# Two layers with scale, shift and layer norm on eight pairs of sequences: w_in loaded ahead of x of pair 2, and new orders of work on every engine

### Which function is being tuned?

```python
def _layer_norm(x, gamma, beta, eps=1e-05):
    mean = jnp.mean(x, axis=(-2, -1), keepdims=True)
    var = jnp.mean(jnp.square(x - mean), axis=(-2, -1), keepdims=True)
    return (x - mean) * jax.lax.rsqrt(var + eps) * gamma + beta

h = _noise_encoding(t, E)
h = jax.nn.silu(h @ W1 + b1)
h = h @ W2 + b2
scale = (h @ Wsc + bsc)[:, None, :]
shift = (h @ Wsh + bsh)[:, None, :]
out = jax.nn.silu(scale * _layer_norm(x, gamma, beta) + shift)
out = out @ W_in + b_in
out = jax.nn.silu(scale * _layer_norm(out, gamma, beta) + shift)
out = out @ W_out + b_out
return out + x
```

### What does the change do?

`w_in` (256 KB) is asked for ahead of x of pair 2 (512 KB) and no longer behind it. The lists of calls of TensorE, VectorE, ScalarE and GpSimd are put in another order, and the tables with them. The products of zeros are 24 and were 23, and lie in other gaps. The statistics products are 18 and were 17, since `var1` of pair 3 and `vars` of pair 0 no longer share one. One of the two sums of w_in stands ahead of the first silu, and the wait for `eps_set` ahead of it too. The arithmetic of each call is as before.

```diff
@@ sync: loads
             sp.dma_start(beta_sb[:], beta).then_inc(beta_in, 16)
+            sp.dma_start(win_sb[:], w_in).then_inc(win_in, 16)
             sp.dma_start(x_sb[:, 2], x[2]).then_inc(x_in[2], 16)
-            sp.dma_start(win_sb[:], w_in).then_inc(win_in, 16)
             sp.dma_start(x_sb[:, 3], x[3]).then_inc(x_in[3], 16)
@@ gpsimd
             weigh_gamma(0, 1)
+            power(1)
             pool.wait_ge(beta_in, 16)
             weigh_beta(0, 1)
-            power(1)
             centre1(1, 1)
...
@@ scalar
             copy_cond_rows()
+            act.wait_ge(eps_set, 1)
             copy_beta()
+            sum_w_in(1)
             act.wait_ge(cond_ready, 1)
             activate1(0, 0, 0)
             activate1(0, 0, 1)
             activate1(0, 1, 0)
             activate1(0, 1, 1)
+            activate1(1, 0, 0)
             sum_w_in(0)
-            activate1(1, 0, 0)
-            sum_w_in(1)
             activate1(1, 0, 1)
             activate1(1, 1, 0)
             activate1(1, 1, 1)
-            act.wait_ge(eps_set, 1)
+            square2(0, 0, 0)
             square2(0, 1, 0)
-            square2(0, 0, 0)
             square2(0, 1, 1)
             square2(0, 0, 1)
+            activate1(2, 0, 0)
+            activate1(2, 0, 1)
+            activate1(2, 1, 0)
+            square2(1, 0, 0)
+            activate1(2, 1, 1)
+            square2(1, 1, 0)
             square2(1, 0, 1)
-            activate1(2, 0, 0)
-            activate1(2, 1, 0)
-            activate1(2, 1, 1)
-            activate1(2, 0, 1)
-            square2(1, 0, 0)
-            square2(1, 1, 0)
             square2(1, 1, 1)
...
@@ vector
             encoding()
-            bn_stats1(0, 0)
             bn_stats1(0, 1)
             dve.wait_ge(eps_set, 1)
             aggregate1(0, 1)
+            bn_stats1(0, 0)
             aggregate1(0, 0)
+            negate_mean(0)
             deviation(0)
+            spread1(0, 1)
             spread1(0, 0)
-            centre_b_in()
-            spread1(0, 1)
-            negate_mean(0)
             weigh_gamma(0, 0, 0, 1)
             stats1_variance(0)
...
             negate_mean(1)
+            spread1(1, 0)
             spread1(1, 1)
             weigh_gamma(1, 0, 0, 2)
-            spread1(1, 0)
+            stats1_variance(1)
+            centre_b_in()
             weigh_beta(0, 0, 1, 1)
             weigh_beta(0, 0, 0, 1)
-            stats1_variance(1)
             add_b_cond()
+            weigh_beta(1, 0, 0, 2)
+            bn_stats1(2, 0)
             bn_stats1(2, 1)
-            bn_stats1(2, 0)
...
@@ tensor
             warm(8)
+            pe.wait_ge(consts_set, 2)
+            warm(3)
+            hidden1()
             mean_of_b_in()
-            warm(5)
-            hidden1()
-            pe.wait_ge(consts_set, 2)
             stats(0)
-            warm(1)
             hidden2_rows()
             stats(1)
+            warm(1)
             hidden2()
-            warm(5)
+            warm(6)
             stats(2)
             cond_rows_begin()
+            stats(3)
             cond_rows_end()
-            stats(3)
+            warm(2)
             conditioning()
-            warm(4)
+            warm(3)
             pe.wait_ge(win_in, 16)
+            warm(1)
             layer1_half(0, 1, 0, 0)
             layer1_half(0, 0, 0, 0)
+            layer1_half(0, 0, 0, 1)
             stats(4)
             layer1_half(0, 1, 0, 1)
-            layer1_half(0, 0, 0, 1)
             layer1_half(0, 1, 1, 0)
+            stats(5)
             layer1_half(0, 1, 1, 1)
             layer1_half(0, 0, 1, 0)
-            stats(5)
+            stats(6)
             layer1_half(0, 0, 1, 1)
-            stats(6)
             layer1(1, 0, 0)
+            stats(7)
+            layer1(1, 1, 0)
+            stats(8)
             layer1(1, 0, 1)
-            stats(7)
-            stats(8)
-            layer1(1, 1, 0)
+            stats(9)
             layer1(1, 1, 1)
...
```

More of the change, by code:

```diff
@@ L24 @@
 assert C == 2
-PRODUCTS = (('Y', 0, 1, 0, 2, 0), ('Y', 0, 0, 0, 2, 1), ('Y', 1, 0, 0, 2, 3), ('Y', 1, 1, 0, 2, 2), ('Y', 2, 1, 0, 2,
[6 rows of a table removed]
+PRODUCTS = (('Y', 0, 1, 0, 2, 0), ('Y', 0, 0, 0, 2, 1), ('Y', 1, 0, 0, 2, 2), ('Y', 1, 1, 0, 2, 3), ('Y', 2, 1, 0, 2,
[6 rows of a table added]
 ACCUMULATORS = 5
@@ L37 @@
 STATS = ((('mean1', 0),), (('var1', 0),), (('mean1', 1),), (('var1', 1),), (('mean1', 2),), (('var1', 2),), (('mean2',
[2 rows of a table removed]
[2 rows of a table added]
     ('mean2', 5)), (('mean2', 6), ('vars', 5)), (('vars', 6), ('mean2', 7)), (('vars', 7),))
[L41 to L52, removed]
+Y_DONE = ((0, 1), (0, 0), (1, 0), (1, 1), (2, 0), (2, 1), (3, 0), (3, 1), (4, 1), (4, 0), (5, 1), (5, 0), (6, 0), (6,
+    1), (7, 0), (7, 1))
+O_DONE = ((0, 0, 0, 2), (0, 1, 0, 2), (1, 0, 0, 2), (1, 1, 0, 2), (2, 0, 0, 2), (2, 1, 0, 2), (3, 1, 0, 2), (3, 0, 0,
+    2), (4, 0, 0, 2), (4, 1, 0, 2), (7, 1, 0, 1), (7, 0, 0, 1), (7, 0, 1, 1), (5, 1, 0, 2), (5, 0, 0, 2), (6, 1, 0,
+    2), (6, 0, 0, 2), (7, 1, 1, 1))
+FINISHED = ((0, 0, 0, 2), (0, 1, 0, 2), (1, 0, 0, 2), (1, 1, 0, 2), (2, 0, 0, 2), (2, 1, 0, 2), (3, 1, 0, 2), (3, 0,
+    0, 2), (4, 0, 0, 2), (7, 1, 0, 1), (4, 1, 0, 2), (5, 1, 0, 2), (5, 0, 0, 2), (6, 1, 0, 2), (7, 0, 0, 1), (7, 0, 1,
+    1), (6, 0, 0, 2), (7, 1, 1, 1))
+BN_DONE = ((0, 1), (0, 0), (1, 1), (1, 0), (2, 0), (2, 1), (3, 1), (3, 0), (4, 1), (5, 1), (5, 0), (4, 0), (6, 0), (6,
+    1), (7, 0), (7, 1))
+AGGREGATED = ((0, 1), (0, 0), (1, 1), (1, 0), (2, 0), (2, 1), (3, 1), (3, 0), (5, 1), (4, 1), (5, 0), (4, 0), (6, 1),
+    (6, 0), (7, 0), (7, 1))
 DEVIATIONS = (0, 1, 2, 3, 4, 5)
@@ L56 @@
 NEGATED = (0, 1, 2, 3, 4, 5)
-SPREADS = ((0, 0), (0, 1), (1, 1), (1, 0), (2, 1), (2, 0), (3, 0), (3, 1), (4, 0), (5, 0))
+SPREADS = ((0, 1), (0, 0), (1, 0), (1, 1), (2, 0), (2, 1), (3, 1), (3, 0), (4, 0), (5, 0))
 VAR1 = (0, 1, 2, 3, 4, 5)
@@ L62 @@
 VAR2 = (0, 1, 2, 3, 4, 5, 6, 7)
[L63 to L68, removed]
+WEIGHTED = ((0, 1, 1), (0, 1, 0), (0, 0, 0), (0, 0, 1), (1, 0, 1), (1, 0, 0), (1, 1, 1), (1, 1, 0), (2, 1, 1), (2, 1,
+    0), (2, 0, 1), (3, 0, 0), (3, 0, 1), (2, 0, 0), (3, 1, 1), (3, 1, 0), (4, 0, 1), (4, 0, 0), (4, 1, 1), (4, 1, 0),
+    (5, 1, 1), (5, 0, 0), (5, 1, 0), (5, 0, 1), (6, 0, 0), (6, 0, 1), (6, 1, 1), (6, 1, 0), (7, 0, 1), (7, 0, 0), (7,
+    1, 0), (7, 1, 1))
@@ L69 @@
+NORMALISED = ((0, 0), (0, 1), (1, 1), (1, 0), (2, 0), (2, 1), (3, 1), (3, 0), (4, 1), (4, 0), (5, 1), (5, 0), (7, 0),
+    (6, 0), (7, 1), (6, 1))
 SCALED_DVE = ((0, 0, 0, 1), (0, 0, 1, 1), (1, 0, 0, 2), (2, 0, 0, 2))
 Z1_DVE = ((0, 0, 1, 1), (0, 0, 0, 1), (1, 0, 0, 2), (2, 0, 0, 2))
-SHIFTED_DVE = ((2, 1), (4, 0), (4, 1), (5, 0), (6, 1), (7, 1))
+SHIFTED_DVE = ((2, 1), (4, 1), (4, 0), (5, 0), (6, 1), (7, 1))
 CENTRED_ACT = ((4, 1), (5, 0), (6, 1))
-ACT1 = ((0, 0, 0), (0, 0, 1), (0, 1, 0), (0, 1, 1), (1, 0, 0), (1, 0, 1), (1, 1, 0), (1, 1, 1), (2, 0, 0), (2, 1, 0),
-    (2, 1, 1), (2, 0, 1), (3, 0, 1), (3, 0, 0), (3, 1, 0), (3, 1, 1), (4, 0, 0), (4, 1, 0), (4, 0, 1), (4, 1, 1), (5,
-    0, 0), (5, 1, 0), (5, 0, 1), (5, 1, 1), (6, 1, 0), (6, 0, 0), (6, 0, 1), (6, 1, 1), (7, 1, 0), (7, 1, 1), (7, 0,
+ACT1 = ((0, 0, 0), (0, 0, 1), (0, 1, 0), (0, 1, 1), (1, 0, 0), (1, 0, 1), (1, 1, 0), (1, 1, 1), (2, 0, 0), (2, 0, 1),
+    (2, 1, 0), (2, 1, 1), (3, 0, 1), (3, 0, 0), (3, 1, 0), (3, 1, 1), (4, 1, 1), (4, 1, 0), (4, 0, 0), (4, 0, 1), (5,
+    1, 0), (5, 0, 0), (5, 0, 1), (5, 1, 1), (6, 0, 0), (6, 1, 0), (6, 0, 1), (6, 1, 1), (7, 1, 0), (7, 1, 1), (7, 0,
@@ L76 @@
     0), (7, 0, 1))
[L77 to L84, removed]
@@ L85 @@
-POWERS = ((('1', 0),), (('1', 1),), (('1', 2),), (('2', 0),), (('1', 3),), (('1', 4),), (('2', 1),), (('2', 2),),
+SQUARES = ((0, 0, 0), (0, 1, 0), (0, 1, 1), (0, 0, 1), (1, 0, 0), (1, 1, 0), (1, 0, 1), (1, 1, 1), (2, 1, 0), (2, 0,
+    1), (2, 1, 1), (2, 0, 0), (3, 0, 0), (3, 0, 1), (3, 1, 1), (3, 1, 0), (4, 0, 1), (4, 0, 0), (4, 1, 0), (4, 1, 1),
+    (5, 1, 0), (5, 1, 1), (5, 0, 0), (5, 0, 1), (6, 0, 0), (6, 0, 1), (6, 1, 0), (6, 1, 1), (7, 0, 1), (7, 1, 1), (7,
+    0, 0), (7, 1, 0))
+ACT2 = ((0, 0, 0), (0, 1, 0), (0, 1, 1), (0, 0, 1), (1, 1, 0), (1, 0, 1), (1, 0, 0), (1, 1, 1), (2, 0, 0), (2, 1, 0),
+    (2, 1, 1), (3, 1, 1), (2, 0, 1), (3, 1, 0), (3, 0, 0), (3, 0, 1), (4, 1, 1), (4, 1, 0), (4, 0, 0), (4, 0, 1), (5,
+    0, 0), (5, 1, 0), (5, 0, 1), (7, 0, 0), (7, 0, 1), (7, 1, 0), (7, 1, 1), (6, 0, 1), (6, 0, 0), (5, 1, 1), (6, 1,
+    0), (6, 1, 1))
@@ L86 @@
+POWERS = ((('1', 0),), (('1', 1),), (('1', 2),), (('1', 3),), (('2', 0),), (('2', 1),), (('1', 4),), (('2', 2),),
     (('1', 5),), (('2', 3),), (('2', 4),), (('2', 5),), (('2', 6),), (('2', 7),))
-CENTRED_POOL = ((0, 1), (1, 1), (2, 1), (3, 0), (3, 1), (5, 1), (4, 0), (6, 0), (7, 0), (7, 1))
-SCALED_POOL = ((0, 1), (1, 1), (2, 1), (3, 0), (3, 1), (4, 1), (4, 0), (5, 1), (5, 0), (6, 1), (6, 0), (7, 1), (7, 0))
```

(367 more changed lines are left out.)

### What did one profiled run look like?

The page is one execution under the profiler, slowest core; times in us unless marked ns, Lnnn a source line. Parts: engine busy times, 40 slices in busy tenths (PEclk is TensorE's granted clock), DMA queues, the critical chain, the costliest instruction groups (busy, mean ns, idle before and its releaser), DMA issues.

```text
span 77.7 us, 1187 instructions
## 1 busy us (share of the span) xinstructions
PE 71.9 (93%) x280; PEld 37.1 (48%) x281; DVE 63.1 (81%) x188; ACT 56.3 (73%) x177; POOL 43.9 (57%) x54
## 2 busy tenths in 40 slices
PE   3999798899989999999999999999999999999950
PEld 1367546486453544345445444345353445654420
DVE  1077689999999999999999989993999999219560
ACT  4201712798999999999999999999999998700000
POOL 6000068997969999999997999999030120000000
PEclk9999999999999999999999999999999999999999
DMA  1799999999900000033030030070000035602844
GB/s 3 261 439 391 426 398 402 404 401 413 390 27 0 4 0 0 0 135 135 0 135 0 0 143 4 0 270 0 4 4 0 0 135 197 256 19 110 295 163 174
DMA packets 5047, 11.92 MB, mean 154 GB/s; under 512 B 688, under 2 KB 1200, under 8 KB 4912
## 3 DMA queue, kind: packets, MB, share of 16 engines
q1 hardware_dynamic: 4896, 11.33, 38.3%
q10 hardware_dynamic: 144, 0.52, 1.6%
HBM read 7.65 MB, written 4.19 MB: 153 GB/s over the span
## 4 chain that ended last, share of the span: by engine, by line
PE 68%; DMA 12%; DVE 7%; SPq 5%; ACT 3%; issue 2%; ACTq 0%
PE acc L1014 32%; PE acc L994 30%; DMA x_sb<-x_dram 12%; PE acc L1024 4%; DVE bn L605 4%; PE stat L972 2%; ACT squares L445 2%; SPq L281 1%; DVE act L684 1%; ACT act L427 1%; DVE o_sb L732 1%; SPq L280 1%; SPq L282 1%; SPq L279 1%; SPq L278 1%
## 5 line engine op out<-in xcount | busy, mean ns | idle before, releaser
L427 ACT ACTIVATE act<-act,cond 128x256 f32<-128x256 f32 x64 | 35.6, 603 | 1.4 <-DVE cond L598 0.4
L994 PE MATMUL acc<-act,win_sb 128*128 128x512 f32 x56 | 26.2, 603 | 0.0
L1014 PE MATMUL acc<-act,wout_sb 128*128 128x512 f32 x56 | 25.7, 598 | 0.0
L315 POOL TENSOR_TENSOR rstd<-variance,minus_half 128x2 f32<-128x2 f32 (+1 forms) x14 | 10.4, 747 | 16.9 <-DVE variance L656 9.0
L329 POOL TENSOR_TENSOR act<-act,gamma_sb 128x512 f32<-128x512 f32 x13 | 16.4, 1279 | 0.4
L732 DVE SCALAR_TENSOR_TENSOR o_sb<-acc,const_sb,x_sb 128x512 f32<-128x512 f32 (+1 forms) x18 | 12.0, 683 | 4.4 <-PE acc L1014 4.1
L1014 PEld LDWEIGHTS acc<-act,wout_sb 128*128 128x128 f32 x56 | 10.2, 190 | 10.7 <-issue 7.4
L994 PEld LDWEIGHTS acc<-act,win_sb 128*128 128x128 f32 x56 | 9.9, 190 | 10.9 <-issue 5.3
L445 ACT ACTIVATE squares<-acc,shift 128x256 bf16<-128x256 f32 x32 | 14.7, 470 | 0.0
L721 DVE SCALAR_TENSOR_TENSOR act<-acc,shift,gamma_sb 128x256 f32<-128x256 f32 x32 | 14.5, 476 | 0.2 <-ACT squares L445 0.2
L727 DVE SCALAR_TENSOR_TENSOR act<-act,rstd,beta_ps 128x512 f32<-128x512 f32 x16 | 11.8, 740 | 0.0
(11 more groups left out here) (67 smaller groups left out, 54.0 us busy)
## 6 DMA issues: line engine op xcount, KB each, us to landing
x_sb<-x_dram SPq DMA_DIRECT2D x7, 512.0 KB, 12.7
out_dram<-o_sb SPq DMA_DIRECT2D x14, 256.0 KB, 2.0
w_sb<-w_dram SPq DMA_DIRECT2D x1, 1024.0 KB, 6.2
wss_sb<-wss_dram SPq DMA_DIRECT2D x1, 768.0 KB, 8.7
x_sb<-x_dram ACTq DMA_DIRECT2D x1, 512.0 KB, 4.0
out_dram<-o_sb SPq DMA_DIRECT2D x4, 128.0 KB, 2.0
w_sb<-w_dram SPq DMA_DIRECT2D x1, 256.0 KB, 4.2
gamma_sb<-gamma_dram SPq DMA_DIRECT2D x1, 256.0 KB, 6.4
```

What stands on the lines that cost most here:

```text
L315: nc.gpsimd.tensor_tensor(rstd[:, i, 0:k], variance[:, i, 0:k], minus_half[:, 0:k], ALU.pow).then_inc(rstd_ready, 1)
L427: return nc.scalar.activation(buf[:, c, b], buf[:, c, b], ACT.Silu, bias=cond[:, 1, c, i:i + 1], scale=cond[:, 0, c, i:i + 1], **kw)
L994: mm = nc.tensor.matmul(y_slot(p, c)[:].rearrange("p b s -> p (b s)"), win_sb[:, k, c * P:(c + 1) * P], act1[:, p, k].rearrange("p b s -> ...
L1014: mm = nc.tensor.matmul(bank_of(("O", p, c, 0, BP))[:].rearrange("p b s -> p (b s)"), wout_sb[:, k, c * P:(c + 1) * P], act2[:, p, k].rear ...
```

### What were the times without the change?

| | |
|---|---|
| time, median of 3 (us) | 79.63 (79.4 to 79.71) |
| the profiled execution: its own time, its span (us) | 79.5, 77.7 |
| TensorE matmuls, busy | 71.9 us (93%), 280 instructions |
| VectorE, busy | 63.1 us (81%) |
| ScalarE, busy | 56.3 us (73%) |
| GpSimd, busy | 43.9 us (57%) |
| granted TensorE clock, mean of the span | 1.0 of full speed |
| read from HBM, written | 7.65 MB, 4.19 MB |

### Faster or slower?

Slower: a run takes 0.69% more time than it did.

The changed kernel is slower by 0.7%: 80.26 us, median of 7 runs, against 79.67 us for the kernel before, and a ratio of 1.0069, 95% interval 1.0048 to 1.0089. The profiled execution took 80.15 us with a span of 78.3 us.

A forecast was written before the change was run, and what follows sets the result against it. TensorE bounds the kernel from about 22.5 us, ScalarE paces the stretch before; 0.25 us for the earlier first product plus 0.35 for freed ScalarE, less 0.2 for the eighteenth statistics product, makes 0.4 us, so 79.2 us, range 78.4 to 80.2.

The forecast's parts named there:

- TensorE runs without a gap at the full granted clock from about 22.5 us: From there to the last product: products unchanged, so time can be won only ahead of it, and lost anywhere.
- the first product waits 0.28 us for w_in: TensorE's first product of the pairs: with w_in loaded in front the wait goes, counted as 0.25 us won.
- ScalarE, freed of one sum: Stretch up to 22.46 us: one sum of w_in, about 0.6 us, leaves ScalarE; 0.35 us counted as won.
- the eighteenth statistics product: One more statistics product than before, counted as a loss of 0.2 us.
- ScalarE paced the stretch: Up to 22.46 us: ScalarE busy 6.97 of 7.31 us, TensorE 6.80, so ScalarE was said to set the pace.
- the strongest way to a slower kernel: Early w_in sum, b_in centring, later x of pair 2: first silu 0.6 us later, nothing given back, 80.3 us.
- w_in lands over a microsecond sooner: Loads: w_in asked for first lands over a microsecond sooner, x of pair 2 some 0.7 us later.

### Why was the prediction wrong?

The forecast was 79.2 us and the changed kernel took 80.26. The main cause of the slower time is TensorE's clock in the conditioning chain. The change lets the first hidden layer follow eleven products of zeros directly, where the kernel before had thirteen and the mean of b_in. The zeros now end at 5.53 us, the first hidden layer gets its input at 6.13, and TensorE is idle for 0.60 us; then come products of 16 columns and fewer, and just past 8.2 us the granted clock goes from 1.0 to 0.50, 1.2 GHz, until about 11.7 us. With two more products of zeros in that place, and nothing else altered, the clock stayed at 1.0 in the profiled execution and the time was 0.9946 (0.9922 to 0.997) of the kernel before, in place of 1.0069 (1.0048 to 1.0089). The new opening alone, put into the kernel before, made it slower by a ratio of 1.0068 (1.0038 to 1.0098). The mean granted clock of the single runs goes the same way: 0.978 or less in all seven runs of the changed kernel and in all ten of the opening alone, 0.996 or more in all 23 of the kernel before measured beside them, and 0.996 or more in six of the seven with the two products added. The Trainium skill ("TensorE: Matmul & The Clock Gate", section "What's actually happening") says that a gate sets the array's clock by how busy TensorE has recently been, at 1.2 or 2.4 GHz; the trace agrees as to the two levels, with 0.50 and 1.00.

How half a clock on small products becomes a microsecond: with the idle time filled by the two products of zeros, the second layer's rows took 1.08 us, in the changed kernel 1.77. A statistics product behind them took 0.59 us for 0.38, and the six products of zeros queued next ended later as well, so that the rows of scale and shift began at 12.81 us for 11.81. From there all is passed on: first silu 15.50 us for 14.50, first product 16.23 for 15.24, last product's end 75.49 for 74.50.

Point by point:

- It said that TensorE runs without a gap at the full granted clock from about 22.5 us, so that time can be won only ahead of that, and lost anywhere. This held in every trace. But the prediction took the full clock for given ahead of that too, and this is the step that failed: it priced none of the changes to the opening. In the trace of the kernel before TensorE was busy for all 4.00 us from 4 to 8 us, in the changed kernel for 3.26. The change took away two products of zeros and the mean of b_in ahead of the first hidden layer; that was in the diff, and its price, 0.99 us at the last product (75.49 less 74.50 us with two products of zeros added), was not in the sum.
- It said that the first product waits 0.28 us for w_in, and that removing this wins 0.25 us. The wait went, but the term was too large. In the kernel before the first silu ended at 14.91 us, and where a product waits for that silu it starts 0.15 us behind its end (15.09 to 15.24 us with the idle time filled), so at most 0.09 us was to be had. The first silu itself came 0.19 us later (14.50 for 14.31 us), behind the sum of w_in that now stands ahead of it. With the clock up, the first product started 0.09 us later than before, not 0.25 us sooner.
- It said that ScalarE, freed of one sum, saves 0.35 us in the first two pairs, and that the eighteenth statistics product costs 0.2 us. The direction was right and the net too small: TensorE's 0.51 us of gaps in that stretch went to next to none, and its busy time rose by about 0.1 us, so 0.40 us were won where 0.15 were counted. That ScalarE paced the stretch does not follow from its row: ScalarE was busy for 6.97 of 7.31 us, VectorE for 7.29. Which of the reorderings closed the gaps was not tried.
- As the strongest way to a slower kernel it named a first silu 0.6 us later, for the early sum, the centring of b_in and the later x of pair 2, at 80.3 us. The time came out there, 80.26 us, but not in that way. With the clock up the first silu was 0.19 us later; the other microsecond of its 1.19 us was the clock.
- It said that w_in lands over a microsecond sooner. It did: at 13.8 us and not at 15.0 (the start of its issue and the time to landing, 4.90 and 8.9 us, before 5.23 and 9.8). With w_in put behind x of pair 2 again and the clock up, ScalarE waited 0.82 us for it and the first silu began at 15.41 us for 14.50; so the early sum depends on the early load. What the load's place alone is worth in the old order was not measured.

Without the fall of the clock the time is near the forecast: 0.9946 of the kernel before, and a last product that ends 0.31 us sooner. That is partly luck, since two misses nearly cancel: the first product came 0.09 us later where 0.25 us had been counted as won, and 0.40 us were won behind it where 0.15 had been counted.

What exactly makes the clock fall is open. An idle stretch of 0.38 to 0.60 us ahead of the first hidden layer, followed by small products, came before it in the three traces in which it fell: of the changed kernel, of its opening alone in the kernel before, and of the changed kernel with one product of zeros put back ahead of the second layer's rows. But with that one product put back the mean clock was 1.0 in two of five runs, and with the idle stretch filled and w_in behind x of pair 2 again it was 0.976 to 0.978 in four of ten. So the new opening makes the fall likely and the filling makes it rarer, and neither decides it in every run.

A second difference goes with the first in the traces. How far apart the products of zeros start tells when the clock first rose. Until it rose, most of them start 0.42 to 0.43 us apart; the step behind the last of these is shorter, and it ends at 4.94, 5.28 and 5.33 us in the three traces in which the clock later fell, and at 6.08, 6.18 and 6.35 us in the three in which it stayed up. The changed kernel and the one with two products of zeros added run the same instructions on TensorE up to the eleventh product of zeros, behind 5 us, so the edit did not make the rise at 4.9 us come later. Whether the filling or the later rise kept the clock up in that one trace is not settled by it. The runs speak for the filling: the mean clock was 0.996 or more in six of seven, against none of seven without it.

### What carries over to other kernels?

Products of zeros in a waiting chain are part of the schedule. When a diff moves or removes them, look for the stretch in which TensorE will now stand idle and ask what the clock does for the products behind it, even when those are small. A granted clock of 1.0 in the profile of before says nothing of the clock after, if what kept it there is touched. And a wait that is taken off an engine is worth only the time to its next condition, here 0.09 of 0.28 us. Last, one trace is one execution: the clock fell in some runs of a kernel and not in others, so count it over the runs before calling it fixed.

### What did the runs show that was not expected?

The fall came late: TensorE was idle for 0.60 us from 5.53 us, the granted clock fell at about 8.2 us, and it stayed at half until about 11.7 us.

The granted clock as the windows give it does not show the slow start. It reads 1.00 from the first microsecond, but the weight loads of the zeros, one for each product of 512 columns, start 0.43 us apart. That is twice the 0.21 us between the starts of the last two of these products (4.94 and 5.15 us), so half the clock, 1.2 GHz. In the changed kernel:

```profile
4.13 0.15 PEld L925 LDWEIGHTS acc<-zeros 128*128 128x128 bf16 x1 [0.28 <-issue]
4.56 0.15 PEld L925 LDWEIGHTS acc<-zeros 128*128 128x128 bf16 x1 [0.28 <-issue]
4.94 0.10 PEld L925 LDWEIGHTS acc<-zeros 128*128 128x128 bf16 x1 [0.23 <-issue]
```

The step to 4.56 us is 0.43 us long like those before it, and the step to 4.94 us is 0.38, so the clock rose only near 4.9 us. With five zeros in place of three the loads were still 0.43 us apart at 5.84 us. So the spacing of equal products is the surer reading of the clock at the start of a program.
